# Transposing the row strips of wide routed tiles one at a time, in four banks, and splitting the weights behind them

## The edit

The strips of a wide tile go to banks 4, 5, 1 and 3. `turn_r` becomes a generator that hands back control after each strip. With a wide tile current, the next (narrow) tile's strip is still turned in the middle of its gate-up products, and `split_g` follows there. With a narrow tile current, the first strip of the next wide tile is turned ahead of the narrow gate-up products, two behind them, the fourth behind the first line of the previous tile's down products, and the halves of `split_g` behind the second and third line. The load of the gate-up weights after next moves behind them. The first tile's strips are turned between the last shared down products.

```diff
@@ turn_r
-                b, s = 4 + h % 2, at_line[j] + h
+                b, s = (4, 5, 1, 3)[h], at_line[j] + h
...
-            rdone_[j] = toks
+                rdone_[j] = toks
+                yield
@@ gate_up_r
-                if fc == 0 and j + 1 < JOBS:
-                    turn_r(j + 1)
+                if fc == 0:
+                    if j + 1 < JOBS:
+                        for _ in turn_r(j + 1):
+                            pass
+                    split_g(j + 5)
@@ down_r
-        def down_r(j):
+        def down_r(j, between):
...
                 yfree[yslot] = SP.dma(yd[s:s + 128, :], yv, d_yy[yslot], a)
+                next(between, None)
...
+        def rows_and_weights(j):
+
+            yield from turn_r(j + 1)
+            for k in (0, 2):
+                split_g(j + 5, (k,))
+                yield
+
...
         for n, _ in enumerate(down_steps(3, 1)):
-            if n == 3:
-                turn_r(0)
+            if n == 0:
+                first_turns = turn_r(0)
+            next(first_turns, None)
+            if n == 2:
+                next(first_turns)
         split_d(4)
         for j in range(JOBS + 1):
-            turn = None
+            turn, between = None, iter(())
             if j < JOBS:
                 load_down(j + 6)
-                split_g(j + 5)
                 if ORDER[j] < FULL:
                     gate_up_r(j)
+                    load_gate(j + 7)
                 else:
+                    between = rows_and_weights(j)
+                    next(between)
                     turn = gate_up_s(j)
-                    turn_r(j + 1)
-                load_gate(j + 7)
+                    next(between)
+                    next(between)
...
             if j >= 1:
-                down_r(j - 1)
+                down_r(j - 1, between)
             if turn is not None:
+                load_gate(j + 7)
                 turn_s(j, turn)
```

## The computation

```python
probs = jax.nn.softmax(x @ w_gate, axis=-1)               # 2048 tokens, 8 experts
topk_w, topk_ids = jax.lax.top_k(probs, 2)
topk_w = topk_w / jnp.sum(topk_w, axis=-1, keepdims=True)
combine = jnp.sum(topk_w[..., None] * jax.nn.one_hot(topk_ids, E), axis=1)
gu = jnp.einsum('th,ehf->etf', x, w_gate_up)              # h 512, f 2 x 256
act = silu(g) * u                                         # g, u: halves of gu
eo = jnp.einsum('eti,eih->eth', act, w_down)              # i 256, h 512
routed = jnp.einsum('te,eth->th', combine, eo)
shared = silu_and_mul(x @ w_sh_gate_up) @ w_sh_down
x = layernorm(x + routed + shared)
```

## Where the time went without the edit

| | us |
|---|---|
| median of 3 runs | 763.86 (763.2 to 763.97) |
| the profiled execution | 763.75 |
| its span | 762.0 |
| PE busy | 705.7 (93%) |
| DVE busy | 449.9 (59%) |
| ACT busy | 319.1 (42%) |
| POOL busy | 303.6 (40%) |

### One profiled run, no edit

The page is one execution under the profiler, slowest core; times in us unless marked ns, Lnnn a source line. Parts: engine busy times, 40 slices in busy tenths (PEclk is TensorE's granted clock), DMA queues, the critical chain, the costliest instruction groups (busy, mean ns, idle before and its releaser), DMA issues.

```text
span 762.0 us, 16602 instructions
## 1 busy us (share of the span) xinstructions
PE 705.7 (93%) x7004; PEld 575.9 (76%) x7004; DVE 449.9 (59%) x721; ACT 319.1 (42%) x606; POOL 303.6 (40%) x342
## 2 busy tenths in 40 slices
PE   9999999999999999999987988988966989999995
PEld 8678788888877778878866866866855877888884
DVE  4885755766645453888576346346346417667665
ACT  5643543555454433411244454454445433241132
POOL 3565566586545330110143234234233124555322
PEclk9999999999999999999999999899888899999998
DMA  8211142131434140000644664662544455434122
GB/s 288 81 36 44 58 140 71 46 108 63 140 127 127 48 148 28 13 1 2 227 158 149 236 211 150 233 213 79 197 165 150 166 199 167 120 98 124 56 83 83
DMA packets 54190, 92.08 MB, mean 121 GB/s; under 512 B 5152, under 2 KB 20256, under 8 KB 54112
## 3 DMA queue, kind: packets, MB, share of 16 engines
q1 hardware_dynamic: 48432, 72.36, 27.3%
q0 software_dynamic: 5680, 18.62, 8.2%
HBM read 67.36 MB, written 23.59 MB: 119 GB/s over the span
## 4 chain that ended last, share of the span: by engine, by line
PE 75%; DVE 13%; ACT 5%; issue 3%; POOL 1%; DMA 1%; SPq 1%; POOLq 0%; DVEq 0%; ACTq 0%
PE bank L763 18%; PE bank L1283 12%; PE bank L787 9%; PE bank L1332 8%; PE bank L450 8%; PE bank L655 6%; PE bank L579 4%; PE bank L554 3%; PE bank L1258 2%; DVE GL L260 2%; PE bank L692 2%; ACT GH L259 1%; DVE sg L739 1%; PE bank L624 1%; DMA RAW<-in_wvT 1%
## 5 line engine op out<-in xcount | busy, mean ns | idle before, releaser
L236 POOL TENSOR_TENSOR xl<-RAW,xh 128x1024 fp32r<-128x1024 f32 x23 | 55.3, 2404 | 160.1 <-ACT xh L235 139.8
L763 PE MATMUL bank<-XH,GH 128*128 128x512 f32 x256 | 101.8, 398 | 1.5 <-ACT GH L259 0.9
L763 PE MATMUL bank<-XH,GL 128*128 128x512 f32 x256 | 99.8, 390 | 0.0
L763 PE MATMUL bank<-XL,GH 128*128 128x512 f32 x256 | 99.7, 390 | 0.0
L259 ACT ACTIVATE ah<-sg 128x512 fp32r<-128x512 f32 x48 | 30.3, 632 | 163.0 <-DVE sg L739 163.0
L260 DVE TENSOR_TENSOR GL<-RAW,GH 128x1024 fp32r<-128x1024 f32 (+2 forms) x47 | 73.2, 1595 | 25.1 <-ACT GH L259 24.3
L739 DVE TENSOR_TENSOR sg<-sg,bank 128x512 f32<-128x512 f32 x48 | 32.7, 682 | 73.8 <-PE bank L763 34.1
L1148 POOL DMA_INDIRECT xg<-x1d,idxu x39 | 42.6, 1092 | 82.2 <-DVE idxu L1124 41.3
L597 POOL TENSOR_SCALAR rstd<-mv 128x1 f32<-128x1 f32 x48 | 15.2, 318 | 135.3 <-DVE mv L596 134.6
L565 DVE TENSOR_TENSOR r<-bank,vst 128x256 f32<-128x256 f32 x64 | 26.4, 421 | 68.2 <-PE bank L554 67.5
L1258 PE MATMUL bank<-ident,xg 128*128 128x128 f32 x156 | 27.3, 327 | 34.2 <-DVE RL L260 34.2
(11 more groups left out here) (227 smaller groups left out, 1719.1 us busy)
## 6 DMA issues: line engine op xcount, KB each, us to landing
RAW<-in_wgu SPq DMA_DIRECT2D x13, 1024.0 KB, 7.2
yd<-RAW SPq DMA_DIRECT2D x39, 256.0 KB, 2.4
RAW<-in_wsgu SPq DMA_DIRECT2D x14, 512.0 KB, 4.6
RAW<-in_wd SPq DMA_DIRECT2D x13, 512.0 KB, 3.7
x<-in_xtok SPq DMA_DIRECT2D x16, 256.0 KB, 3.5
x1d<-x SPq DMA_DIRECT2D x16, 256.0 KB, 2.3
RAW<-in_wsd SPq DMA_DIRECT2D x8, 512.0 KB, 3.7
out_x<-x SPq DMA_DIRECT2D x16, 256.0 KB, 2.0
```

What stands on the lines that cost most here:

```text
L236: b = PO.op(lambda e: e.tensor_tensor(DL[:, p, :, :], draw[:, rawp(w), :, :], DH[:, p, :, :].bitcast(F32), ALU.subtract), a, dloaded[w], *f)
L763: t = PE.op(lambda e, b=b, k=k, c=c, wt=wt, xx=xx, n=n: e.matmul(bank[b][:], wt[:, p, k, c:c + 128], xx[h][:, k, :], start=(n == 1), stop= ...
```

## Forecast, written ahead of the run

TensorE was taken to bound the kernel. Waits of 34.2 us plus 15.6 us of slow products made 49.8 us; less 7 us coming back, 43 us saved, giving 721 us, range 713 to 733 us.

## On the chip

Faster: a run takes 6.0% less time than it did.

The kernel takes 718.25 us after the change (median, 717.79 to 719.27) against 763.91 us before it, measured side by side: a ratio of 0.940 (95% interval 0.9385 to 0.9419), 45.7 us less. The span of the profiled execution fell from 762.0 to 717.5 us.

What follows compares the result with a forecast made beforehand.

Steps and rivals of the forecast that it cites:

- the eight waits of 34.2 us: Routed stage: TensorE waits eight times for VectorE's RL before transposing gathered rows, up to 7.3 us each; all would go.
- VectorE was in GL each time: At each wait, VectorE is in the next tile's two GL subtractions, 3.70 us, queued ahead of RL.
- the slow products behind each stop: Transposes and down products behind a stop run slowly, 1.06 + about 1.17 us, seven times: 15.6 us to be gained.
- What came back: Time the change costs again, in the opening, the weights split and unused narrow tiles: 7 us off the 49.8 us gain.
- The opening: Strips 0 and 1 want banks 4 and 5 right behind the products that filled them, VectorE in GL: some 3 us.
- The split of a wide tile's weights: Now amid the down products, it ends about when the gate-up products want it: 0.3 us each, 2 us in all.
- the pairs with an unused narrow tile: Where a narrow tile is unused, fewer products cover the previous tile's activation: 2 to 3 us lost.
- two causes, the bank and the queue: Third strip wants bank 4 again, and GL is queued ahead of RL; the change removes both, 49.8 us.
- each strip has products between it and the next: Wide tile's four strips in four banks: products would stand between each strip and the next; no separate size given.
- The shorter GL: VectorE's GL subtraction, away from GpSimd's subtraction, would take 1.2 instead of 1.85 us each.

## Review

### Why the prediction was right, and which of its terms were off

**The main cause.** The rows of a wide tile come in four strips, which TensorE transposes into PSUM banks; ScalarE copies each strip's high part out (RH), VectorE subtracts its low part (RL), and then the bank is free. TensorE stood still because the third strip was transposed into a bank that still held the first one, and the subtraction that frees this bank was queued on VectorE behind 3.70 us of the next tile's weights (GL): 33.1 us in the seven jobs with a narrow tile (3.7 us four times, 4.6 us once, and 6.3 and 7.3 us where the narrow tile is unused). One of these stops, before the change:

```profile
442.91 1.08 ACT L259 ACTIVATE RH<-bank 128x512 fp32r<-128x512 f32 x2
445.79 1.27 DVE L260 TENSOR_TENSOR RL<-bank,RH 128x512 fp32r<-128x512 f32 x2
446.62 1.94 PE L1258 MATMUL bank<-ident,xg 128*128 128x128 f32 x8 [3.75 <-DVE RL L260]
```

The copy RH began at 442.91 us, the subtraction RL of the same strip only at 445.79 us, behind GL. The Trainium skill's page "PSUM — Partial Sum Buffer", section "Engine vs sequencer instructions", calls the queues of ScalarE, VectorE and GpSimd "strict FIFO". By that rule the trace agrees.

More banks or a later split of the weights each removes most of it. With a bank for each strip and nothing else changed, the kernel took 716.56 us; with the strips spread and the weights split behind them, but two banks, 726.46 us; with the strips spread and neither cure, 761.97 us; with both, 718.25 us; before, 763.91 us. The later split was tried only together with the spreading, so what it does with the strips in one piece is not shown.

**The waits.** The prediction said that the eight waits of 34.2 us lay on the path and would go. They have: none for RL is left in the routed stage. It also said that VectorE was in GL each time. That holds for seven of them, 33.1 us. In the eighth, 1.1 us in the opening, VectorE had been idle for 0.37 us when ScalarE's copy let it begin RL: there the third strip waited for its bank with nothing queued ahead.

**The clock.** It said that the slow products behind each stop were worth 15.6 us. Over all seven, the 8 transposes behind the stop and the 24 down products took 13.6 + 47.3 us before and 6.1 + 38.9 us after: 15.9 us. Over 385 to 570 us the granted clock was 0.91 before and is 0.99 now. Before the change it was 0.50 from 417.2 to 419.2 us, right behind a stop of 4.6 us, and 1.00 from 451 to 462 us, where products followed each other. A product of 512 columns started every 0.43 us behind a stop and every 0.23 us elsewhere. These are the two levels, 1.2 and 2.4 GHz, that the Trainium skill's page "TensorE: Matmul & The Clock Gate", section "What's actually happening", gives for an array that had been idle and for a busy one; by that rule the trace agrees.

**What came back.** The prediction allowed 7 us for work that the change makes later or leaves uncovered.

- The opening was put at some 3 us, because the first two strips want banks 4 and 5 right behind the products that filled them. The waits are 3.1 us, and six products behind the longer one ran slowly (2.58 us instead of about 1.4); in exchange two waits of before, 2.6 us, went. From the first of the last shared down products to the first routed gate-up product it is 12.8 us instead of 10.4 us: 2.4 us more. With the first tile's strips turned in one piece again, and all else as in the change, these are 9.4 us, and the kernel took 716.29 us.
- The split of a wide tile's weights was said to end about when the products want it, 0.3 us each. In one pair the first half of GL ends at 445.54 us and the products start at 445.69 us. In the chain the first 24 gate-up products behind such a split take 5.78 us, and 5.5 us where the weights are split ahead of the rows: 0.3 us, seven times, 2 us, as said.
- For the pairs with an unused narrow tile 2 to 3 us were allowed. One wait of 0.6 us came. With four banks, three strips of transposes (0.44 us each) can run in that time. This is the term that was too large.
- Not foreseen: the 24 down products of the last wide tile, behind a wait of 2.4 us that both kernels have, took 7.21 us before and 5.72 us after. The same products behind the same wait took 7.35 us with two banks and all else as in the change, 7.14 us with the first tile's strips in one piece, 5.69 us with nothing but the four banks, and 5.69 us with only the spreading. They come fast or slow whatever the change, so this 1.5 us is chance as far as these runs show.

By the trace: 33.1 + 15.9 + 1.5 - 2.4 - 2 - 0.6 = 45.5 us, less about 1 us, is 44.5 us, the difference of the spans. This last 1 us is what is left over. It would fit the more frequent changes between transposes and products: a pair of a wide and a narrow tile takes 23.36 us, with the banks alone 22.92 us, and 0.3 of these 0.4 us are the wait for GL; but no run isolates it. The forecast was 43 us.

**What was too simple.** The prediction named two causes, the bank and the queue, and let both go together. The runs show that they are one wait with two cures: with four banks the order on VectorE no longer matters (716.56 us with the old one). So the number came out right partly because either cure would have brought most of it. The prediction also said that each strip has products between it and the next. The second and third strip have none, and where the narrow tile is unused the first three follow one another. Where the narrow tile is used, two banks are enough if the weights come behind the rows (23.35 us a pair against 23.36 us); where it isn't, the third strip again waits for its bank, and these two pairs cost 6.1 of the 8.5 us by which the span is longer with two banks.

Against the four banks alone, the rest of the change brought nothing that the times show: 718.25 us (ratio 0.9385 to 0.9419) against 716.56 us (0.936 to 0.9418). In the chains it starts the routed products 4.1 us later, takes 1.8 us more over the five pairs with the narrow tile in use, and 3.3 us less in the two where it is unused.

**The shorter GL.** The prediction expected 1.2 instead of 1.85 us for each half of the weights' subtraction. Measured are 1.22 us; the 1.85 us were in truth, in the job at 442 us, 2.57 us for the first half, which overlapped GpSimd's subtraction, and 1.21 us for the second; by the page of the profile, VectorE's group of GL and the splits recorded with it fell from 73.2 to 53.0 us. It bought nothing: with the banks alone GL still took 1886 ns and the kernel was no slower.

### What to carry to other kernels

When an engine waits for a buffer, look at what stands in the queue ahead of the instruction that frees it: here a subtraction of 0.69 us, behind 3.70 us of weights that nobody was waiting for, held TensorE up for 3.7 us and more each time. Try the smallest cure first; here one line, another bank per strip, gave all that the whole reordering gave. And when TensorE stops for some microseconds, count the slow products behind the stop too: 33.1 us of waits carried another 15.9 us behind them. Behind a stop of 2.4 us, in six kernels, the next 24 products took about 5.7 us in three and 7.1 to 7.4 us in the other three.

### What the runs showed of the hardware

VectorE's subtraction of two SBUF operands of 128x1024 took 1.22 us each of 30 times in the routed stage after the change. Before it, in the job at 442 us, the first half of GL took 2.57 us and the second 1.21 us. The timelines of GpSimd and VectorE there:

```profile
440.94 2.39 POOL L236 TENSOR_TENSOR xl<-RAW,xh 128x1024 fp32r<-128x1024 f32 x1 [7.28 <-ACT xh L235]
...
441.83 2.57 DVE L260 TENSOR_TENSOR GL<-RAW,GH 128x1024 fp32r<-128x1024 f32 x1 [1.74 <-ACT GH L259]
```

GpSimd's own subtraction runs to 443.33 us, GL begins inside it and ends 1.07 us after it. As GL alone takes 1.22 us, it did most of its work once GpSimd was done, and GpSimd's subtraction took the 2.39 us that it also takes alone. The Trainium skill's page "SBUF — State Buffer", section "Who interferes with whom", says that a VectorE instruction with two SBUF inputs contends with a GpSimd instruction that reads SBUF, that the lock on the shared ports is exclusive, and that issue order decides who blocks. By that rule the trace agrees. In these 2.57 us an instruction's length holds a wait that no view lists as one.
